# A two-layer conv and mixture-of-experts kernel: second experts' block list reordered, final sums moved beside the last blocks

### What does this kernel compute?

```python
x = x + _L0_conv_ref(_ln_c(x), L0_conv_codebook, L0_conv_bias)
t = _to_tokens(x)
t = t + _L0_ffn_ref(_ln_t(t), L0_ffn_Wg, L0_ffn_W1, L0_ffn_W2)
x = _from_tokens(t, x)
x = x + _L1_conv_ref(_ln_c(x), L1_conv_bias, L1_conv_up_filter, L1_conv_down_filter)
t = _to_tokens(x)
t = t + _L1_ffn_ref(_ln_t(t), L1_ffn_router_w, L1_ffn_w1, L1_ffn_w2, L1_ffn_w3)
...
# _L1_ffn_ref, by token:
routing_weights, selected_experts = jax.lax.top_k(probs, TOP_K)
routing_weights = routing_weights / routing_weights.sum(axis=-1, keepdims=True)
gate = jax.nn.silu(jnp.einsum('td,edf->tef', x, w1))
up = jnp.einsum('td,edf->tef', x, w3)
h = gate * up * combine[:, :, None]
out = jnp.einsum('tef,efd->td', h, w2)
```

### What was edited?

The second part of the block list is split in two: first the blocks of each expert that hold rows of the groups 0 to 14, then the rest of each expert. An extra count on TensorE, taken when group 15 is ranked, gives these lengths, and the table is made of 16 lists in place of 8. By this order the first 115 blocks hold all answers of the first 15 groups. The last phase is gone; its loads, sums and stores are issued by the engines of the block loop: a load of answers each second block from block 122 on (15 of them), the sums of nine groups each third block from 126 on, eight stores each third block from 129 on. The other 5 loads, 11 sums and 12 stores follow the last block. The loads use six buffers of the convolution. The answers are now scaled by the weight where it lies in the block's rows, so its copy falls away, and a block's load waits for the answer of the block that had the slot (`y_ready`) and not for its split (`x_split`).

```diff
+COVERED = (IMAGE_GROUPS - 1, 0)
+COVERED_GROUPS = QT * (IMAGE_GROUPS - 1)
+COVER = (2 * IG * PIXELS * (IMAGE_GROUPS - 1) + EXPERTS * (P - 1)) // P
...
 def tables_rest(tb, dve, step):
...
+    lists, size = 2 * EXPERTS, tb.REST
+    wide, expert, _, past, index = tb.rest
+    no = r.block_no
+    spread = lambda v: v.unsqueeze(1).to_broadcast([1, size, lists])
...
+        ch.after(nc.vector.tensor_scalar(ro.cover_i[:], ro.cover_i[:], 7, None, ALU.arith_shift_right))
+        ch.after(nc.vector.tensor_copy(tb.cover, ro.cover_i[:]))
     elif step == 1:
...
+        ch.after(nc.vector.tensor_copy(tb.n[:], tb.n_i[:]))
+        ch.after(nc.vector.tensor_tensor(tb.n2[:, 0:EXPERTS], tb.cover, tb.done[:, 0:EXPERTS], ALU.subtract))
+        ch.after(nc.vector.tensor_tensor(tb.n2[:, EXPERTS:lists], tb.n[:], tb.cover, ALU.subtract))
...
     elif step == 2:
...
+        ch.after(nc.vector.tensor_tensor(tb.jump, tb.jump, tb.n2, ALU.subtract))
+        ch.after(nc.vector.tensor_tensor(wide, no[:, 0:size].unsqueeze(2).to_broadcast([1, size, lists]), spread(tb.upto2), ALU.is_ge))
     elif step == 3:
...
+        ch.after(nc.vector.tensor_reduce(index[:, 0:size], wide, AX.X, ALU.add))
+        ch.after(nc.vector.tensor_tensor(wide, wide, spread(tb.jump), ALU.mult))
...
     elif step == 4:
+        ch.after(nc.vector.tensor_reduce(past[:, 0:size], wide, AX.X, ALU.add))
...
     def load(b, slot, again):
         start = row(b)
         if again:
-            sp.wait_ge(ex.x_split, b - U + 1)
+            sp.wait_ge(ex.y_ready, b - U + 1)
         sp.dma_start(ex.xg[:, slot, :], ex.xs[bass.ds(start, P), :]).then_inc(ex.x_in[slot], 16)
...
         nc.scalar.activation(ex.y[:, s % U, :], ex.ps_y[s % 2][:, 0:P], ACT.Copy,
-                             scale=ex.weight[:, s % U:s % U + 1]).then_inc(ex.y_ready, 1)
+                             scale=ex.xg[:, s % U, WEIGHT:WEIGHT + 1]).then_inc(ex.y_ready, 1)
...
-        nc.vector.tensor_copy(ex.weight[:, slot:slot + 1], ex.xg[:, slot, WEIGHT:WEIGHT + 1])
...
+    LOAD, ADD, STORE = {122 + 2 * g: g for g in range(COVERED_GROUPS)}, {126 + 3 * g: g for g in range(9)}, {129 + 3 * g: g for g in range(8)}
...
+def last_load(la, sp, g):
+
+    n, px = g % len(la.rooms), pixels(g % QT)
+    need(sp, la.added, g - len(la.rooms) + 1)
+    sp.dma_start(la.rooms[n][0:px], la.places[0:px, g, :]).then_inc(la.y_in[n], 16)
...
+def last_add(la, dve, g):
+
+    n, px = g % len(la.rooms), pixels(g % QT)
+    y = la.rooms[n][0:px].rearrange("p (t k c) -> p t k c", t=IG, k=2)
+    need(dve, la.y_in[n], 16 * (g // len(la.rooms) + 1))
+    la.nc.vector.tensor_tensor(la.x(g), la.x(g), y[:, :, 0, :], ALU.add).then_inc(la.half, 1)
+    need(dve, la.half, g + 1)
+    la.nc.vector.tensor_tensor(la.x(g), la.x(g), y[:, :, 1, :], ALU.add).then_inc(la.added, 1)
...
+def last_store(la, act, g):
+
+    need(act, la.added, g + 1)
+    act.dma_start(tile_of(la.out, g // QT, g % QT), la.x(g)).then_inc(la.stored, 16)
...
+                if b in la.LOAD:
+                    if la.LOAD[b] == 0:
+                        sp.wait_ge(an.added, GROUPS)
+                        sp.wait_ge(xl_ready, GROUPS)
+                        for s in range(U):
+                            sp.wait_ge(ex.stored[s], 16 * len(range(s, COVER, U)))
+                    last_load(la, sp, la.LOAD[b])
...
+            experts_load(ex, sp, second_part, besides)
+            for s in range(U):
+                sp.wait_ge(ex.stored[s], 16 * ex.STEPS)
+            for g in range(COVERED_GROUPS, GROUPS):
+                last_load(la, sp, g)
...
+            experts_activate(ex, act, besides)
+            for g in range(len(la.STORE), GROUPS):
+                last_store(la, act, g)
...
+            experts_split(ex, dve, besides)
+            for g in range(len(la.ADD), GROUPS):
+                last_add(la, dve, g)
-
-
-def combine_phase(nc, r, ys, out, kept):
...
-            conv1_expert1_phase(nc, io, r, wt, xs, ys, kept)
-        combine_phase(nc, r, ys, out, kept)
+            conv1_expert1_phase(nc, io, r, wt, xs, ys, out, kept)
```

More of the change, by code:

```diff
@@ L479, in __init__ @@
         self.count, self.tail_i = sb("count", [P, EXPERTS]), sb("tail_i", [1, EXPERTS], I32)
+        self.cover_i = sb("cover_i", [1, EXPERTS], I32)
         self.ps_t, self.ps_l, self.ps_rank = ps("t"), ps("l"), ps("rank")
@@ L588, in route_ranks @@
                          ).then_inc(tb.part_counted, 1)
+    if isinstance(ig, int) and (ig, q) == COVERED:
+        nc.tensor.matmul(ro.ps_rank[:, (IG + 1) * EXPERTS:(IG + 2) * EXPERTS], ro.r.ones[:], ro.earlier[:], start=True, stop=True)
     out = lambda t: ro.ps_rank[0:px, t * EXPERTS:IG * EXPERTS]
@@ L605, in route_place @@
     need(dve, ro.rank_ready, g + 1)
+    if isinstance(ig, int) and (ig, q) == COVERED:
+        nc.vector.tensor_scalar(ro.cover_i[:], ro.ps_rank[0:1, (IG + 1) * EXPERTS:(IG + 2) * EXPERTS], float(P - 1), None, ALU.add)
     need(dve, ro.chain, ch.base)
@@ L654, in __init__, with next_cut @@
         cut = lambda at, size: room[:, at:at + size]
-        self.rest = (cut(0, m * EXPERTS).rearrange("p (t e) -> p t e", e=EXPERTS),
-                     *(cut(m * (EXPERTS + k), m) for k in range(4)))
+        taken = [0]
+        def next_cut(cols):
+            taken[0] += cols
+            return cut(taken[0] - cols, cols)
+        lists = 2 * EXPERTS
+        square = lambda: next_cut(lists * lists).rearrange("p (a b) -> p a b", b=lists)
+        self.rest = (next_cut(self.REST * lists).rearrange("p (t e) -> p t e", e=lists), *(next_cut(m) for _ in range(4)))
+        self.below2, self.sums2 = square(), square()
+        self.cover, self.n2, self.upto2, self.jump = (next_cut(k) for k in (EXPERTS, lists, lists, lists))
+        self.begin = next_cut(lists + 1)
         self.below, self.sums = sb("below", [1, EXPERTS, EXPERTS]), sb("sums", [1, EXPERTS, EXPERTS])
@@ L752, in tables_rest @@
         ch.after(nc.vector.tensor_scalar(tb.n_i[:], tb.n_i[:], 7, None, ALU.arith_shift_right))
+        ch.after(nc.vector.tensor_scalar(ro.cover_i[:], ro.cover_i[:], 7, None, ALU.arith_shift_right))
+        ch.after(nc.vector.tensor_copy(tb.cover, ro.cover_i[:]))
     elif step == 1:
-        ch.after(nc.vector.tensor_copy(tb.upto[:], tb.n_i[:]))
-        ch.after(nc.vector.tensor_tensor(tb.n[:], tb.upto[:], tb.done[:, 0:EXPERTS], ALU.subtract))
-        ch.after(nc.vector.tensor_tensor(ro.count[0:1], tb.upto[:], tb.done[:, 1:EXPERTS + 1], ALU.subtract))
@@ L757, in tables_rest @@
-        tables_sums(tb, dve, ch)
-    elif step == 2:
-        ch.after(nc.vector.tensor_copy(tb.rest[1][:, 0:EXPERTS - 1], tb.part[1][:, tb.PACKED:tb.PART]))
-        tables_passed(tb, dve, ch, tb.rest, tb.REST, EXPERTS - 1)
-    elif step == 3:
-        tables_rows(tb, dve, ch, tb.rest, tb.REST, tb.PART, ro.count[0:1], tb.done[:, 0:1], tb.rest_ready)
-    elif step == 4:
+        ch.after(nc.vector.tensor_copy(tb.n[:], tb.n_i[:]))
+        ch.after(nc.vector.tensor_tensor(tb.n2[:, 0:EXPERTS], tb.cover, tb.done[:, 0:EXPERTS], ALU.subtract))
@@ new lines, in tables_rest @@
+        ch.after(nc.vector.tensor_tensor(tb.n2[:, EXPERTS:lists], tb.n[:], tb.cover, ALU.subtract))
+        ch.after(nc.vector.tensor_tensor(tb.below2, no[:, 0:lists].unsqueeze(2).to_broadcast([1, lists, lists]),
+                                         no[:, 0:lists].unsqueeze(1).to_broadcast([1, lists, lists]), ALU.is_ge))
+        ch.after(nc.vector.tensor_tensor(tb.sums2, tb.below2, tb.n2.unsqueeze(1).to_broadcast([1, lists, lists]), ALU.mult))
+        ch.after(nc.vector.tensor_reduce(tb.upto2, tb.sums2, AX.X, ALU.add))
+    elif step == 2:
+        ch.after(nc.vector.scalar_tensor_tensor(tb.begin[:, 0:EXPERTS], no[:, 0:EXPERTS], float(REGION // P), tb.done[:, 0:EXPERTS],
+                                                ALU.mult, ALU.add))
+        ch.after(nc.vector.scalar_tensor_tensor(tb.begin[:, EXPERTS:lists], no[:, 0:EXPERTS], float(REGION // P), tb.cover,
+                                                ALU.mult, ALU.add))
+        ch.after(nc.vector.memset(tb.begin[:, lists:lists + 1], float(EXPERTS * REGION // P)))
+        ch.after(nc.vector.tensor_tensor(tb.jump, tb.begin[:, 1:lists + 1], tb.begin[:, 0:lists], ALU.subtract))
+        ch.after(nc.vector.tensor_tensor(tb.jump, tb.jump, tb.n2, ALU.subtract))
+        ch.after(nc.vector.tensor_tensor(wide, no[:, 0:size].unsqueeze(2).to_broadcast([1, size, lists]), spread(tb.upto2), ALU.is_ge))
+    elif step == 3:
+        ch.after(nc.vector.tensor_reduce(index[:, 0:size], wide, AX.X, ALU.add))
+        ch.after(nc.vector.tensor_tensor(wide, wide, spread(tb.jump), ALU.mult))
+        ch.after(nc.vector.tensor_scalar(past[:, 0:size], index[:, 0:size], float(EXPERTS), float(-EXPERTS), ALU.is_ge, ALU.mult))
+        ch.after(nc.vector.tensor_tensor(index[:, 0:size], index[:, 0:size], past[:, 0:size], ALU.add))
+        ch.after(nc.vector.tensor_copy(expert[:, 0:EXPERTS - 1], tb.part[1][:, tb.PACKED:tb.PART]))
```

(60 more changed lines are left out.)

### What did one profiled run look like?

How to read it: one execution, slowest core, us unless ns; L and a number is a source line. 1 busy time by engine, 2 the same in 40 slices (tenths; PEclk the granted TensorE clock), 3 DMA queues, 4 the chain that set the end, 5 groups by cost and what they waited for, 6 DMA issues and landing times. The chain is left out here.

```text
span 1395.9 us, 27083 instructions
## 1 busy us (share of the span) xinstructions
PE 1089.8 (78%) x6193; PEld 861.0 (62%) x6193; DVE 944.4 (68%) x3778; ACT 640.4 (46%) x1375; POOL 736.3 (53%) x719
## 2 busy tenths in 40 slices
PE   1499422599999998996599797799798699999920
PEld 0499421488887877895355454455464588888810
DVE  6766343587676666654757767768766799999954
ACT  1465335355554543443335645646545355545510
POOL 0333336577777777544602663564554766666610
PEclk9999755699999999998699999899899699999965
DMA  9233253222223225222500220220111333333369
GB/s 214 76 107 105 36 176 93 71 71 78 77 72 81 76 69 166 80 63 79 162 12 16 57 65 18 56 68 17 28 27 37 83 99 90 92 91 88 93 174 252
DMA packets 100979, 119.20 MB, mean 85 GB/s; under 512 B 29041, under 2 KB 81712, under 8 KB 99950
## 3 DMA queue, kind: packets, MB, share of 16 engines
q1 hardware_dynamic: 68031, 70.36, 19.6%
q0 software_dynamic: 20928, 40.15, 9.6%
q10 hardware_dynamic: 11887, 7.12, 1.9%
HBM read 67.55 MB, written 46.27 MB: 82 GB/s over the span
## 5 line engine op out<-in xcount | busy, mean ns | idle before, releaser
L627 POOL DMA_INDIRECT routed<-r_xn,r_slot x160 | 173.1, 1082 | 205.0 <-DVEq L616 162.0
L1125 POOL DMA_INDIRECT routed<-r_xn,r_slot x160 | 157.9, 987 | 78.8 <-issue 59.7
L1960 PE MATMUL c_pz<-c_c,down 116*120 116x512 f32 (+1 forms) x392 | 194.1, 611 | 0.0
L1239 POOL DMA_INDIRECT answers<-c_x x152 | 150.7, 992 | 81.0 <-ACT c_x L1232 52.0
L1588 POOL DMA_INDIRECT answers<-c_c x152 | 145.6, 958 | 79.3 <-issue 72.5
L1223 PE MATMUL r_ps_xy<-w,c_x 128*128 x1216 | 165.7, 280 | 23.2 <-DVE e_xl L1180 22.8
L1223 PEld LDWEIGHTS r_ps_xy<-w,c_x 128*128 128x128 f32 x1216 | 148.7, 193 | 32.0 <-issue 31.3
L1213 DVE COPY c_x<-r_ps_ht 128x512 f32<-128x512 f32 x152 | 104.4, 687 | 66.3 <-PE r_ps_ht L1205 63.8
L1934 PE MATMUL c_py<-c_xh,gl 121*116 121x512 f32 (+1 forms) x196 | 121.4, 619 | 29.9 <-DVE c_xl L2063 28.0
L2073 DVE SCALAR_TENSOR_TENSOR c_c<-c_a 116x1024 f32<-116x1024 f32 (+1 forms) x60 | 76.3, 1272 | 70.3 <-ACT c_a L2018 68.8
L1232 ACT ACTIVATE c_x<-r_ps_xy,c_x 128x128 f32<-128x128 f32 x152 | 55.8, 367 | 147.0 <-PE r_ps_xy L1223 143.7
(11 more groups left out here) (257 smaller groups left out, 2852.6 us busy)
## 6 DMA issues: line engine op xcount, KB each, us to landing
answers<-answers SPq DMA_DIRECT2D x32, 480.0 KB, 7.2
c_c<-routed SPq DMA_DIRECT2D x159, 66.0 KB
c_w<-in_w SPq DMA_DIRECT2D x26, 393.8 KB, 3.8
c_x<-routed SPq DMA_DIRECT2D x152, 66.0 KB
routed<-r_xn,r_slot POOLq DMA_INDIRECT x320, 2.4
c_x<-in_xh SPq DMA_DIRECT2D x4, 1170.0 KB
w1l<-in_w SPq DMA_DIRECT2D x2, 2048.0 KB, 11.2
out<-x ACTq DMA_DIRECT2D x16, 240.0 KB, 5.2
```

Source lines behind the costliest of these rows:

```text
L627: ro.nc.gpsimd.indirect_dma_start(ro.xs, bass.IndirectOffsetOnAxis(ap=ro.slot[0:px, q, c:c + 1], axis=0), ro.xn[0:px, q, k, t, :], None).t ...
L1125: ro.nc.gpsimd.indirect_dma_start(ro.xs, bass.IndirectOffsetOnAxis(ap=ro.slot[0:px, q, c:c + 1], axis=0), ro.xn[0:px, q, k, t, :], None).t ...
L1239: ex.nc.gpsimd.indirect_dma_start(ex.ys, bass.IndirectOffsetOnAxis(ap=ex.dest[:, slot:slot + 1], axis=0), ex.y[:, slot, :], None).then_inc ...
L1960: ins = nc.tensor.matmul(ps_z[q % 3][0:rows, :], r.down[0:PPX, m * TPX:m * TPX + rows], c[0:PPX, p % R, :], start=p == ROWS * q, stop=p == ...
```

### How fast was the old version?

| | |
|---|---|
| time, median of 3 runs | 1393.38 us (1393.05 to 1397.52) |
| the profiled execution's own time | 1397.74 us |
| its span | 1395.9 us |
| busy share of the span | TensorE 78%, VectorE 68%, GpSimd 53%, ScalarE 46% |
| transfers | 119.20 MB, mean 85 GB/s |
| loads of answers, both layers | 32 of 480 KB (and 8 of 384 KB), median 7.2 us to landing |
| stores of the output | 16 of 240 KB (and 4 of 192 KB), median 5.2 us to landing |

### What was predicted before the run?

TensorE was taken to set the pace during the second experts, then full DMA engines at the end. The terms -32 + 10 + 5 + 5 - 1 = -13 us gave 1380 us, 8 in 10 between 1367 and 1393 us.

### What happened to the run time?

Faster: a run takes 1.7% less time than it did.

The changed kernel takes 1370.31 us (median of 4 runs, 1369.85 to 1372.18) against 1393.62 us before (4 runs beside it): 0.983 of the time, 95% interval 0.981 to 0.985, so 23.3 us less. The profiled execution has a span of 1370.4 us (its own time 1372.18 us). Both profiled executions, before and after, lie above the median of their kernel, the one before by more, so the traces differ by 25.5 us where the medians differ by 23.3.

A forecast was written before the change was run, and what follows sets the result against it.

The forecast's parts named there:

- The end: Behind the last block: 5 loads, 12 stores and 11 sums take about 29 us instead of 61 us, removing 32 us.
- the 8 us: Behind the last block: first landing and last store, on top of 21 us of transfers, making about 29 us.
- The additions: Last 26 blocks: nine groups' additions cost VectorE 14 us; after its slack the net is 10 us.
- the transfers: Covered blocks: block loads wait for the answer's scaling and queue behind 480 KB loads, 5 us more.
- 4 us of slack: VectorE's slack among the last 26 blocks, about 0.13 us a block, taking the additions from 14 to 10 us.
- The tables: First blocks: four wide operations doubled from 768 to 1536 elements and some eight small ones add 5 us.
- The copy that falls away: Blocks elsewhere: removing VectorE's 1-column copy, shown at 144 ns, saves only its issue interval, about 1 us.
- The rival that would have made it slower: Last 30 blocks each 1.2 us longer instead of 0.5, giving back 36 us, near 1401 us; chance of slower 0.12.

### Why was the prediction right, and where its terms were off?

The main cause is the overlap: loads, sums and stores that stood alone behind the blocks now run while TensorE works. With the same kernel but all 20 groups put back behind the last block, the time was that of the kernel before (1395.6 against 1395.2 us, ratio 1.0003), although the new block order, the new tables, the changed load gate (a block's load waits for an earlier block's answer), the sixth buffer and the dropped phase were all still in it. So the overlap carries the 23.3 us by which the change is faster. The trace of the change prices both sides: the part behind the last answer fell from 61.5 to 24.5 us, and the last 30 blocks grew from 44.7 to 54.5 us.

The direction and the range (1367 to 1393 us) held; the 1380 us forecast lay 10 us too high, and the time 3 us above the range's lower end. The two large misses, about 5 us each, point the same way and don't cancel. Term by term, as the traces have it:

- **The end, forecast -32 us, measured -37.0.** The forecast took 5.3 MB at 250 GB/s, 21 us, and put 8 us on top for a first landing and a last store. The part took 24.5 us: 22.1 us in which 5.7 MB moved at a mean of 257 GB/s (1345.9 to 1368 us), and 2.4 us with a DMA share of 0.02. The mis-sized term is the 8 us. The first of the remaining loads was issued only at 1350.7 us, behind the last scatter, but stores of groups already summed ran meanwhile: the DMA share was 0.93 from 1340 to 1350 us and 0.94 in the next ten. Here a latency was paid only where no other transfer was left. A second chain runs beside the transfers: the sums of the groups already loaded last until 1353.8 us, and the fourth of the last five loads is issued at 1352.3 us, when a sum has freed its buffer.
- **The additions, forecast +10 us, and the transfers, forecast +5 us on top; measured +9.8 together.** The additions came out near their forecast, partly by luck: it was 14 us of VectorE less 4 us of slack, and the trace has 12.0 us (9 x 1.33) of which 9.3 show. The failed step is the sum of the two. All three costs are over the run with all 20 groups behind the last block, one trace each. With the covered loads cut to eight columns the additions alone cost 9.3 us; with the additions cut to one column 7.3 us remained, and the waits put most of them down to transfers, to block loads (TensorE 3.7 us, its weight loads, in the same stalls, 5.2 us) and scatters (3.2 us); with both, 10.3 us. They are two limits on the same blocks: while VectorE lengthens the stretch, the transfers get the time they need, and only one wait of 1.0 us for them was left. Nearly the larger of the two is paid, not the sum. Whether the old load gate, which let a block's load start earlier, would have spared the 7.3 us was not tried. The Trainium skill ("DMA: Bandwidth & Descriptors", Issuing engines are not separate DMA queues) says that transfers started by ScalarE, SyncE or GpSimd run on the same 16 DMA engines and interleave. The traces agree: GpSimd's scatters landed in 4.6 us (median) beside SyncE's loads, in 2.5 us when these loads were cut to eight columns, and in 2.2 us before.
- **The tables, forecast +5 us, measured +5.2.** Four operations of 768 elements on one partition, 0.94 us each, became four of 1536 elements at 1.73 to 1.75 us, 3.2 us more; the rest is put down to the small operations. In the first blocks VectorE is busy for 22.4 of 25 us (1100 to 1125 us), and TensorE's wait for it rose from 3.5 to 8.1 us. The stretch took 23.7 to 23.8 us in all four traces with the new tables. No run took the tables out, so that they are the whole of the 5.2 us is argued from these rows.
- **The copy that falls away, forecast -1 us, measured -1.9 us** over blocks 8 to 121. A 1-column copy is shown at 144 ns, but it started 0.06 us after the operation before it, and the next one 0.06 us after it. The Trainium skill ("Perfetto Trace Analysis", Optimizing Scalar/DVE Operations) says the same of the overhead of one operation: about 60 ns of engine time on SBUF, and about twice that shown. The stretch took 166.6 to 167.3 us in all four traces without the copy, 169.0 in the one with it. Whether the copy, the new load gate or SyncE's block loop, which the change also writes out in full, made the 1.9 us was not tried.
- **The rival that would have made it slower**, block loads so late that each of the last 30 blocks takes 1.2 us longer, did not come: the mean block there took 0.33 us longer (9.8 us over 30 blocks). It was not far off in kind, since the block loads do come late once the additions are cut to one column.

The profile's sum closes: -37.0 + 9.8 + 5.2 - 1.9 = -23.9 us, and -1.6 us lie ahead of the first block, where only the extra count is new. That start lay between 1096.4 and 1100.2 us in the four traces with this same code, so 1.6 us can't be told from the spread.

### What carries over to other kernels?

A last phase that is all transfers can go under a compute stage whose DMA engines have room (a share of 0.33 here), if the work is ordered so that the first results are complete early; what it is worth is the phase's length less what the covered stage gets longer, read from a per-block instruction in both traces. Where work on two engines is added to the same stretch, take the larger of the two delays as the first estimate and the sum as the bound; here they were 9.3 and 7.3 us, and 10.3 together. Before putting a latency on top of a transfer time, ask whether other transfers are queued then; here 2.4 us were left of 8.

### What was not expected of the hardware?

- Two dependent additions of 0.69 us: the second started 0.72 us after the first, for whose result it waits, and 0.84 us in the last phase before, where the wait also stepped a counter. An operation that doesn't need that result followed the second addition after 0.61 us, and so did the next group's first addition, which has a wait of its own for its load (1346.43 and 1347.04 us). So it was waiting for the operation just ahead that cost about 0.11 us, not the semaphore as such, and nine groups took 12.0 us (9 x 1.33) of VectorE instead of the 13.8 us (9 x 1.53) that the old phase's spacing gives.
- TensorE's granted clock stayed at 1.00 (2.4 GHz) from 1300 to 1340 us, although it was busy for only 17.2 of each 20 us there.
- The block loop ran with the DMA engines at a share of 0.88 to 0.90 (239 to 244 GB/s) and scatters landing in twice the time (4.6 against 2.2 us), with a single wait of 1.0 us for them.
